# Second attention of a fused block: units at other slots, keys and values stored more compactly

## The chip, the cores and the metric

One core of one Trainium2 chip runs the whole program. The metric is the device time in microseconds (us), the median of three runs. PE is the matrix engine (TensorE), DVE the vector engine, ACT the scalar engine, POOL the GpSimd engine; SP issues most of the DMAs.

## The reference

Eight batches of 112 tokens with 256 features pass four residual blocks, each on a layer norm of `x`, with a context of 375 keys per batch:

```python
x = x + attention0(norm(x), ctx, ctx)      # one head
x = x + experts0(norm(x))                  # 8 experts, top 2, Sinkhorn routing of 20 iterations
x = x + attention1(norm(x), ctx, ctx)      # 16 heads of 16 features, softmax, output projection
x = x + experts1(norm(x))                  # 8 experts, top 2, softmax routing
```

Attention 1 is `softmax(q k^T / 4) v` per head, joined and multiplied with `Wo`.

## The kernel before

**Stages.** `routing(0)` runs the Sinkhorn iterations on DVE, with a small column sum on PE in each. Between these sums PE computes the keys and values of attention 1 ahead of time, in 32 pieces (`piece(n)`, L659: batch `n // 4`; parts 0 and 1 are the keys, parts 2 and 3 the values, and after part 3 a matmul with a negated identity, L681, leaves the low halves of the keys). ACT evicts each piece (L1012 to L1046): `khi`, `klo` in float16, and the values `vst` in float32, padded from 16 to 32 columns per head (16 values, a one, 15 zeros). POOL fills the padding once (L501). For each batch SP then writes four DMAs to DRAM (`kv_out`, L322): the high keys twice, the values, the low keys. A fifth, `kones`, fills the rows of constants once (L384).

**End of `routing(0)`.** PE orders its queue by hand (L703 to L733): pieces up to 27; then, after DVE's mask (L1350), the counts (L708) and the ranks; pieces 28 to 31; four register loads of expert numbers (L725); the inverse permutation (L729), which waits for DVE's one-hot tables (L1380); eight more register loads (L733). From the inverse DVE makes the indices (L1386), POOL gathers the token rows of the 21 tiles (L521), and PE turns them (`turn_x`, L743), two tiles ahead of the experts' first product (`gate_up`, L774). `turn_x` also loads one of the nine registers that are left, behind its transposes (L748). `xThi` and `xTlo`, the turned tiles, lie over `khi`, `klo` and `vst`, so ACT waits for all `kv_out` before `experts(0)` (L1111). PE, too, starts `experts(0)` only when all pieces are evicted (L751). The weights come in chunks of 768 KB through two stage buffers (`chunk_in`, L356), and SP has those of the next phase behind the last `kv_out`.

**Attention 1** (L927 to L948 on PE) runs over batches `b` and, inside, over pairs of heads `h`. In each pair PE issues for two heads the scores of batch `b+1` (L895, for the maximum) and the transposed shifted scores of batch `b` (L906, for the exponent), every second pair also a quarter of the product with the values (L921). DVE takes the maxima (L1526); three banks hold scores, so PE can be at most three heads ahead. ACT takes the exponents (L1142). Everything else of the batches is cut into units, and `UNITS` names the head slot `h` behind which each engine handles a unit, and the batch as a distance from `b`. PE's part is in `unit` (L833), ACT's in L1114, DVE's in its `unit`:

- `xnT1` turns the normalised rows, `q` projects them (L849), POOL splits q in high and low halves (`q_parts`, L486 and L488), `place0` and `place1` spread them over the heads' rows (L857), and `shift0` and `shift1` subtract the maxima (PE L864, DVE L1504).
- `avT` turns the sums, and DVE divides (L1508, L1509); `cat` turns back (L872); `wo` is the projection (L877), and DVE adds twice (L1513, L1516).
- `xnT2` and `logits` (L881) are the next layer's router.

DVE in addition adds the experts' results (`combine`, L1448, L1450) and makes the layer norms (`spread`, L1467 to L1474; POOL's power L477; `normal`, L1483). Units take two banks in turn, so a unit also waits until the one two places earlier has been evicted (`taken`, L814).

SP loads keys (`keys_in`, one DMA of 750 KB, three buffers) and padded values (`values_in`, one of 750 KB, two buffers).

## Time and profile before

| what | us |
| --- | --- |
| median of three runs (lowest, highest) | 649.63 (649.54, 649.86) |
| the profiled execution | 651.96 |
| its span, first to last instruction | 650.2 |
| PE busy in the span | 542.6 (83%) |
| DVE busy | 423.2 (65%) |
| ACT busy | 316.0 (49%) |
| POOL busy | 125.8 (19%) |

The profile is one execution. Busy times are shares of the whole span; what a stage can gain is read from the stage itself. `PEclk` is the granted clock of PE: 1.00 is the upper of its two levels, 0.50 the lower.

### The profile page before, as it was taken

Reading aid. Unit: us, or ns where it says so; the run is one execution under the profiler, and the core shown is the slowest. Engines: PE = TensorE matmul, PEld = TensorE weight load, DVE = VectorE, ACT = ScalarE, POOL = GpSimd, SP = SyncE. Lnnn points to the kernel's source line nnn. Section 1 sums busy time; section 2 is a strip of 40 time slices with the busy share of each in tenths; the row PEclk is TensorE's granted clock in tenths of the full one; section 3 lists DMA queues with packets and bytes.
Section 4 is the critical chain, followed back from the end, with each engine's and each line's share of the span. In section 5 each row is a group of like instructions: output and inputs, shape, how many; then the busy total and the mean of one; then the engine's idle time right before and its main releaser. Section 6 shows DMA issues by size and latency. Waiting matters only on the chain.

```text
span 650.2 us, 13170 instructions
## 1 busy us (share of the span) xinstructions
PE 542.6 (83%) x3993; PEld 369.5 (57%) x3993; DVE 423.2 (65%) x1168; ACT 316.0 (49%) x751; POOL 125.8 (19%) x155
## 2 busy tenths in 40 slices
PE   6987688771999999999997499999988449999990
PEld 5865444441666566666664267767766236666650
DVE  3688555550677688788786477788882346774554
ACT  1456454450788555464554035555564017873320
POOL 4111200004700000000466100111100047102440
PEclk9989655575899999999999558999995559999995
DMA  8645543457554344445463932333331226521116
GB/s 233 203 165 168 210 154 131 161 180 247 161 164 139 110 142 150 142 121 172 139 204 122 222 129 66 110 106 104 97 120 29 88 72 195 129 91 35 57 66 186
DMA packets 35933, 89.77 MB, mean 138 GB/s; under 512 B 4584, under 2 KB 23472, under 8 KB 35840
## 3 DMA queue, kind: packets, MB, share of 16 engines
q1 hardware_dynamic: 31840, 77.94, 38.5%
q0 software_dynamic: 4032, 11.02, 5.8%
q8 instruction: 38, 0.62, 0.4%
q14 instruction: 23, 0.19, 0.1%
HBM read 68.10 MB, written 22.38 MB: 139 GB/s over the span
## 4 chain that ended last, share of the span: by engine, by line
PE 65%; DVE 18%; issue 6%; DMA 6%; ACT 3%; POOL 1%; SPq 1%; POOLq 0%; DVEq 0%; ACTq 0%
PE bank L774 25%; PE bank L797 11%; DVE region L1526 6%; PE bank L785 4%; PE bank L921 2%; PE bank L674 2%; DMA region<-normal_rows,gi 2%; PE bank L849 2%; PE bank L743 2%; PE bank L895 1%; DMA keys<-region 1%; PE bank L877 1%; PE bank L906 1%; PE bank L697 1%; PE bank L598 1%
## 5 line engine op out<-in xcount | busy, mean ns | idle before, releaser
L774 PE MATMUL bank<-whi,region 128*128 x504 | 172.8, 385 | 0.0
L1229 DVE SCALAR_TENSOR_TENSOR wlo<-stage,whi 128x768 f16<-128x768 f32 x96 | 91.3, 958 | 17.0 <-ACT whi L969 16.5
L1090 ACT ACTIVATE sg<-bank 128x256 f32<-128x256 f32 x126 | 48.4, 384 | 104.3 <-PE bank L774 103.8
L774 PE MATMUL bank<-wlo,region 128*128 x252 | 97.1, 385 | 0.0
L1422 DVE SCALAR_TENSOR_TENSOR hh<-bank,sg 128x256 f32<-128x256 f32 x126 | 53.2, 423 | 59.8 <-ACT sg L1090 52.6
L528 POOL DMA_INDIRECT token_results<-region,si x42 | 47.9, 1140 | 209.3 <-DVE region L1436 208.4
L969 ACT ACTIVATE whi<-stage 128x768 f16<-128x768 f32 x96 | 80.5, 847 | 0.1
L1142 ACT ACTIVATE region<-bank 125x336 f32<-125x336 f32 x128 | 54.9, 454 | 47.2 <-PE bank L906 45.6
L774 PEld LDWEIGHTS bank<-whi,region 128*128 128x128 f16 x504 | 50.0, 99 | 48.5 <-issue 3.1
L1526 DVE TENSOR_REDUCE region<-bank 112x1 f32<-112x375 f32 x128 | 65.1, 538 | 9.8 <-PE bank L895 9.1
L797 PE MATMUL bank<-whi,hThi 128*128 x252 | 68.8, 273 | 1.0 <-DVE hTlo L1428 0.8
L797 PE MATMUL bank<-whi,hTlo 128*128 x252 | 68.7, 273 | 0.0
L797 PE MATMUL bank<-wlo,hThi 128*128 x252 | 68.7, 273 | 0.0
L521 POOL DMA_INDIRECT region<-normal_rows,gi x42 | 42.2, 1006 | 103.1 <-DVE gi L1386 91.0
L1428 DVE TENSOR_TENSOR hTlo<-bank,hThi 128x256 f16<-128x256 f32 x126 | 52.3, 415 | 2.3 <-ACT hThi L1097 2.3
L785 PE MATMUL bank<-ident,hh 128*128 128x128 f32 x252 | 48.4, 274 | 1.1 <-DVE hh L1422 0.9
L1097 ACT CAST hThi<-bank 128x256 f16<-128x256 f32 x126 | 47.1, 374 | 3.9 <-PE bank L785 3.9
L895 PE MATMUL bank<-wlo,region 64*112 64x375 f16 x128 | 40.9, 390 | 6.6 <-DVE region L1526 6.6
L785 PEld LDWEIGHTS bank<-ident,hh 128*128 128x128 f32 x252 | 34.0, 141 | 19.0 <-DVE hh L1422 2.8
L906 PE MATMUL bank<-region,wlo 64*125 64x112 f16 x384 | 42.3, 246 | 1.0 <-ACT region L1142 1.0
L1436 DVE SCALAR_TENSOR_TENSOR region<-bank,region 128x256 f32<-128x256 f32 x84 | 34.9, 416 | 2.4 <-PE bank L797 2.3
L774 PEld LDWEIGHTS bank<-wlo,region 128*128 128x128 f16 x252 | 25.0, 99 | 17.2 <-issue 0.8
(234 smaller groups left out, 863.2 us busy)
## 6 DMA issues: line engine op xcount, KB each, us to landing
stage<-in_wst SPq DMA_DIRECT2D x48, 768.0 KB, 4.2
values<-region SPq DMA_DIRECT2D x8, 750.0 KB
wlo<-keys SPq DMA_DIRECT2D x8, 750.0 KB, 11.3
region<-values SPq DMA_DIRECT2D x8, 750.0 KB
keys<-region SPq DMA_DIRECT2D x24, 187.5 KB
whi<-token_results SPq DMA_DIRECT2D x16, 224.0 KB, 5.5
normal_rows<-xn SPq DMA_DIRECT2D x2, 896.0 KB, 6.3
normal_rows<-xn SPq DMA_DIRECT2D x8, 224.0 KB, 3.1
```

The source lines that it names most:

```text
L528: pool.indirect_dma_start(out=y_dram, out_offset=bass.IndirectOffsetOnAxis(ap=si[:, s:s + 1], axis=0), in_=yacc[:, s, :], in_offset=None). ...
L774: last = pe.matmul(pb[par][:, :], st[:, s, k, :], mvg[:, w, ds(off + k * 2 * FC, 2 * FC)], start=(n == 0), stop=(n == 3 * KD - 1))
L785: last = pe.transpose(pb[2 + par][:, k * 128:(k + 1) * 128], hh[:, par, k * 128:(k + 1) * 128], ident[:])
L797: last = pe.matmul(pb[4 + par][:, 0:D], st[:, par, k, :], mvg[:, w, ds(off + KD * 2 * FC + k * D, D)], start=(n == 0), stop=(n == 3 * (FC ...
L906: last = pe.matmul(pb[3 + n % 2][0:KC, j * T:(j + 1) * T], kpk[r:r + 64, b % 3, g, j * KC:(j + 1) * KC], qpk[r:r + 64, b % 3, g, :], start ...
L969: nc.scalar.mul(whi[:, c[0], ds(c[1] * EW + half * (EW // 2), EW // 2)], stage[:, v, half * (EW // 2):(half + 1) * (EW // 2)], WSCALE).the ...
L1090: nc.scalar.activation(sg[:, par, :], pb[par][:, 0:FC], ACT.Silu, scale=1.0 / WSCALE).then_inc(S("silu_ready"), 1)
L1142: nc.scalar.activation(eT[:, n % (2 * HP), :], pb[3 + n % 2][0:KC, 0:NKC * T], ACT.Exp, scale=DK ** -0.5).then_inc(S("e_ready"), 1)
L1229: nc.vector.scalar_tensor_tensor(wlo[:, w, at], stage[:, v, half * (EW // 2):(half + 1) * (EW // 2)], WSCALE, whi[:, w, at], ALU.mult, ALU ...
L1422: nc.vector.scalar_tensor_tensor(hh[:, par, :], pb[par][:, FC:2 * FC], 1.0 / WSCALE, sg[:, par, :], ALU.mult, ALU.mult).then_inc(S("h_read ...
L1428: nc.vector.tensor_tensor(hTlo[:, par, :, :].rearrange("p k n -> p (k n)"), pb[2 + par][:, 0:FC], hThi[:, par, :, :].rearrange("p k n -> p ...
L1526: nc.vector.tensor_reduce(amax[:, half, g, at:at + 1], pb[n % 3][0:T, 0:KEYS], AX.X, ALU.max).then_inc(S("max_ready"), 1)
```

## The change

- The units of attention 1 get other slots: `avT` and `xnT1` move from the pair of heads 4, 5 to 6, 7; `cat` from 6, 7 to 8, 9; `wo` and `q` from 8, 9 to 10, 11, with `wo` first; `shift0` from 10, 11 to 12, 13, ahead of `place0`. Several units can now share a slot. DVE's second `normal` moves from head 15 to 14.
- Values are stored and loaded unpadded (375 KB a batch in place of 750). They land in one buffer `vraw`, and POOL copies them into the padded `vpk` (`widen`), whose padding it fills once.
- The high keys are written once. The load of a batch's keys is four DMAs of 32 and 16 partitions, 562.5 KB; the constant rows go directly into the three key buffers once, in two DMAs of 16 partitions, right behind the keys of batch 0 (1500 KB of writes to DRAM at L384 go away).
- `khi`, `klo` and `vst` now lie over tiles 6 and later of `xThi` and `xTlo`, and ACT's wait for `kv_out` moves to tile 6. The first two weight chunks of the next phase are loaded behind `kv_out(1)` and `kv_out(2)`.
- In `routing(0)` pieces 26 and 27 move behind the ranks, pieces 27 to 31 behind the inverse. Before the inverse three registers are loaded in place of four, behind it none in place of eight; `turn_x` loads the other 18, one a tile, ahead of its wait for the rows. In layer 1 the numbers stay, and only the place in `turn_x` moves.

```diff
-KV_PARTS = 4
+KV_PARTS = 3
...
-READ_FIRST, READ_THEN = 4, 8
+READ_FIRST, READ_THEN = (3, 4), (0, 8)
+
+BEFORE_RANK, BEFORE_INVERSE = 26, 27
+
+SHARED_FROM = 6
...
-UNITS = {0: ("xnT2", -2), 2: ("shift1", 0), 3: ("logits", -2), 4: ("avT", -1), 5: ("xnT1", 2), 7: ("cat", -1),
-         8: ("q", 2), 9: ("wo", -1), 10: ("shift0", 1), 12: ("place0", 2), 14: ("place1", 2)}
+UNITS = {0: (("xnT2", -2),), 2: (("shift1", 0),), 3: (("logits", -2),), 6: (("avT", -1), ("xnT1", 2)), 8: (("cat", -1),),
+         10: (("wo", -1), ("q", 2)), 12: (("shift0", 1), ("place0", 2)), 14: (("place1", 2),)}
...
+def units_here(b, h):
+
+    for name, step in UNITS.get(h, ()):
+        if 0 <= b + step < B and (name, b + step) not in sum(BEFORE.values(), ()):
+            yield name, b + step
...
-        kd_dram = nc.dram_tensor("keys1", [B, 2, 4 * DK, HG * KEYS], F16, kind="Internal").ap()
-        vd_dram = nc.dram_tensor("values1", [B, KC, NKC * HEADS * 2 * DK], F32, kind="Internal").ap()
+        kd_dram = nc.dram_tensor("keys1", [B, 2, 2, DK, HG * KEYS], F16, kind="Internal").ap()
+        vd_dram = nc.dram_tensor("values1", [B, KC, NKC * D], F32, kind="Internal").ap()
...
-        at[0] = 0
+        at[0] = SHARED_FROM * 128
         khi = carve16(128, 2, KD, KEYS)
         klo = carve16(128, 2, KD, KEYS)
-        vst = carve(KC, 2, NKC * HEADS * 2 * DK)
...
+        at[0] = XT // 2 + SHARED_FROM * 128
+        vst = carve(KC, 2, NKC * D)
...
+        vraw = whi[0:KC, 1, 2 * TOPK * B * D:2 * (TOPK * B * D + NKC * D)].bitcast(F32)
...
-                at = kd_dram[b].rearrange("s (w d) (g k) -> w (d g) s k", w=4, k=KEYS)
+                at = kd_dram[b].rearrange("s w d (g k) -> w (d g) s k", k=KEYS)
                 sp.wait_ge(S("kh_sb"), 2 * b + 2)
-                for w in (0, 3):
-                    sp.dma_start(at[w], khi[:, u, :, :]).then_inc(S(f"kv_out{u}"), 16)
+                sp.dma_start(at[0], khi[:, u, :, :]).then_inc(S(f"kv_out{u}"), 16)
...
-                             ).then_inc(S(f"k_in{u}"), 16)
+                for s in range(2):
+                    low = kpk[64 * s:64 * s + 2 * DK, u, :, :].rearrange("p g k -> p (g k)")
+                    sp.dma_start(low, kd_dram[b, s].rearrange("w d n -> (w d) n")).then_inc(S(f"k_in{u}"), 16)
+                    high = kpk[64 * s + 3 * DK:64 * s + 4 * DK, u, :, :].rearrange("p g k -> p (g k)")
+                    sp.dma_start(high, kd_dram[b, s, 0]).then_inc(S(f"k_in{u}"), 16)
...
-                if b >= 2:
-                    sp.wait_ge(S("av_ps"), (b - 1) * QUADS)
-                sp.dma_start(vpk[:, b % 2, :, :].rearrange("p j n -> p (j n)"), vd_dram[b]
-                             ).then_inc(S(f"v_in{b % 2}"), 16)
+                if b:
+                    sp.wait_ge(S("v_sb"), b)
+                sp.dma_start(vraw, vd_dram[b]).then_inc(S("v_in"), 16)
...
-            sp.dma_start(kd_dram.rearrange("b s (w d) n -> w (b s) d n", w=4)[2],
-                         a["kones"].unsqueeze(0).to_broadcast([2 * B, DK, HG * KEYS])).then_inc(S("kones_out"), 16)
...
-
-            with sp.Fori(E // 2, (PHASES[0] + 1) * E // 2) as i:
+                if b in (1, 2):
+                    chunk_in(E + b - 1, b - 1, E + b - 2)
+
+            with sp.Fori(E // 2 + 1, (PHASES[0] + 1) * E // 2) as i:
                 for v in range(2):
                     chunk_in(i * 2 + v, v, i * 2 + v - 1)
             results_in(sp, 0, 0)
             results_in(sp, 0, 1)
-            sp.wait_ge(S("kones_out"), 16)
             for u in range(2):
                 sp.wait_ge(S(f"kv_out{u}"), 16 * KV_PARTS * B // 2)
             keys_in(0)
+            for s in range(2):
+                sp.dma_start(kpk[64 * s + 2 * DK:64 * s + 3 * DK, :, :, :].rearrange("p u g k -> p u (g k)"),
+                             a["kones"].unsqueeze(1).to_broadcast([DK, 3, HG * KEYS])).then_inc(S("kones_in"), 16)
...
+            def widen(b):
+
+                pool.wait_ge(S("v_in"), 16 * (b + 1))
+                if b >= 2:
+                    pool.wait_ge(S("av_ps"), (b - 1) * QUADS)
+                pool.tensor_copy(vpk[:, b % 2, :, :].rearrange("p j (h w) -> p (j h) w", w=2 * DK)[:, :, 0:DK],
+                                 vraw.rearrange("p (n w) -> p n w", w=DK)).then_inc(S("v_sb"), 1)
...
-                    pool.wait_ge(S("la_ready"), B)
-                    g(pool.memset(vst[:], 0.0))
-                    pool.memset(vst[:].rearrange("p u (n w) -> p u n w", w=2 * DK)[:, :, :, DK], 1.0
-                                ).then_inc(S("vst_ready"), 1)
                 else:
                     pool.wait_ge(S("y_acc"), TILES * PHASES[0])
                     pool.memset(amax[:], 0.0).then_inc(S("amax_ready"), 1)
+                    wide = vpk[:].rearrange("p u j (h w) -> p (u j h) w", w=2 * DK)
+                    g(pool.memset(wide[:, :, DK:2 * DK], 0.0))
+                    g(pool.memset(wide[:, :, DK], 1.0))
                     root1(0, 0)
                     q_parts(0)
                     root1(1, 0)
                     q_parts(1)
+                    widen(0)
                     for b in range(B + 2):
                         if b + 2 < B:
                             root1(b + 2, 0)
+                        if b + 1 < B:
+                            widen(b + 1)
+                        if b + 2 < B:
                             q_parts(b + 2)
                         if 0 <= b - 1 < B:
...
-                    for n in range(SINK_ITERS + AHEAD, 4 * B - 4):
+                    for n in range(SINK_ITERS + AHEAD, BEFORE_RANK):
                         piece(n)
...
                 if lay == 0:
-                    for n in range(4 * B - 4, 4 * B):
+                    for n in range(BEFORE_RANK, BEFORE_INVERSE):
                         piece(n)
...
-                for s in range(READ_FIRST):
+                for s in range(READ_FIRST[lay]):
                     pe.reg_load(expert_at[s], te[0:1, s:s + 1])
...
-                for s in range(READ_FIRST, READ_FIRST + READ_THEN):
+                if lay == 0:
+                    for n in range(BEFORE_INVERSE, 4 * B):
+                        piece(n)
+                for s in range(READ_FIRST[lay], READ_FIRST[lay] + READ_THEN[lay]):
                     pe.reg_load(expert_at[s], te[0:1, s:s + 1])
...
                 def turn_x(s):
+                    at = READ_FIRST[lay] + READ_THEN[lay] + s - 2
+                    if s >= 2 and at < TILES:
+                        pe.reg_load(expert_at[at], te[0:1, at:at + 1])
...
                                             yacc[:, s, k * 128:(k + 1) * 128], ident[:])
                     last.then_inc(S("rows_turned"), 1)
-                    at = READ_FIRST + READ_THEN + s - 2
-                    if s >= 2 and at < TILES:
-                        pe.reg_load(expert_at[at], te[0:1, at:at + 1])
...
-                    pe.wait_ge(S(f"k_in{b % 3}"), 16 * (b // 3 + 1))
+                    pe.wait_ge(S(f"k_in{b % 3}"), 64 * (b // 3 + 1))
+                    if b == 0:
+                        pe.wait_ge(S("kones_in"), 32)
...
-                    pe.wait_ge(S(f"v_in{b % 2}"), 16 * (b // 2 + 1))
+                    pe.wait_ge(S("v_sb"), b + 1)
...
-                    if b == 0 and part == 0:
-                        act.wait_ge(S("vst_ready"), 1)
-                    to = vst[:, b % 2, :].rearrange("p (j h w) -> p j h w", j=NKC, w=2 * DK)
                     if part == 0:
...
-                                             pb[6][0:KC, :].rearrange("p (n w) -> p n w", w=DK))
+                        ins = nc.scalar.copy(vst[:, b % 2, 0:2 * D], pb[6][0:KC, :])
...
-                        ins = nc.scalar.copy(to[:, 2, :, 0:DK], pb[7][0:KC, 0:D].rearrange("p (n w) -> p n w", w=DK))
+                        ins = nc.scalar.copy(vst[:, b % 2, 2 * D:3 * D], pb[7][0:KC, 0:D])
...
+                    if lay == 0 and s == SHARED_FROM:
+
+                        for u in range(2):
+                            act.wait_ge(S(f"kv_out{u}"), 16 * KV_PARTS * B // 2)
...
-            for u in range(2):
-                act.wait_ge(S(f"kv_out{u}"), 16 * KV_PARTS * B // 2)
             experts(0)
...
                     if h in (11, 12, 13) and 0 <= b - 1 < B:
                         spread(b - 1, 1, h - 11)
-                    if h == 15 and 0 <= b - 1 < B:
+                    if h == 14 and 0 <= b - 1 < B:
                         normal(b - 1, 1)
```

## Rows read from the trace of the kernel before

**Rows 1.** Stretches; PE, PEld, DVE, ACT, POOL busy (count), PEclk, DMA share, GB/s
```profile
150.00:161.00 11.00, 1.51 (x18) 1.35 (x18) 0.53 (x4) 0.00 (x0) 6.87 (x7) 0.50 0.86 272
422.00:437.00 15.00, 13.54 (x211) 10.38 (x211) 12.95 (x38) 8.71 (x22) 2.08 (x4) 1.00 0.35 104
```

**Rows 2.** The chain of waits, end of routing(0): start, us, what
```profile
134.09 9.45 DMA keys<-region
...
145.05 5.53 issue
150.59 1.15 PE bank L729 x16
...
153.71 8.10 DMA region<-normal_rows,gi
...
167.58 1.29 PE bank L774 x6
```

**Rows 3.** Timeline of the same stretch: start, us, engine, line, operation, [idle before]
```profile
135.22 0.19 DVE L1350 TENSOR_TENSOR msk<-mh 112x64 f16<-112x64 f16 x1
...
136.27 2.65 PE L674 MATMUL bank<-wv,ctT 128*125 128x256 f32 x6
...
139.08 0.53 PE L708 MATMUL bank<-msk,ones 112*112 112x8 f16 x8
```

**Rows 4.** Timeline of routing(1)
```profile
520.10 0.91 PE L708 MATMUL bank<-msk,ones 112*112 112x8 f16 x8 [3.31 <-DVE msk L1350]
...
522.79 0.18 DVE L1363 TENSOR_SCALAR te<-tef 112x21 int32<-112x21 f32 x1
...
525.14 1.29 DVE L1380 TENSOR_TENSOR region<-iota,low 112x1024 f16<-112x1024 f16 x2
```

**Rows 5.** Register loads: ns min/median/max, first and last start
```profile
L748 PEldq TENSOR_LOAD <-te x18: 297/301/311, 163.0 to 552.6; - x18
L733 PEldq TENSOR_LOAD <-te x16: 296/308/1993, 150.7 to 529.0; - x16
L725 PEldq TENSOR_LOAD <-te x8: 301/526/1880, 144.7 to 524.1; - x8
```

**Rows 6.** Timeline, key pieces at the lower and at the upper clock
```profile
133.64 2.84 PE L668 MATMUL bank<-ctT,wk 128*128 128x375 f32 x4 [0.82 <-ACT region L1023]
...
139.95 1.50 PE L668 MATMUL bank<-ctT,wk 128*128 128x375 f32 x4
```

**Rows 7.** The chain of waits, one period of attention 1 apart
```profile
436.77 1.07 PE bank L849 x8
451.86 1.07 PE bank L849 x8
```

**Rows 8.** Timeline of DVE in that period
```profile
437.88 0.39 DVE L1497 TENSOR_TENSOR region<-bank,bq 128x224 f32<-128x224 f32 x1 [1.20 <-PE bank L849]
439.04 0.55 DVE L1526 TENSOR_REDUCE region<-bank 112x1 f32<-112x375 f32 x1 [0.77 <-PE bank L895]
...
443.71 0.40 DVE L1483 TENSOR_SCALAR xn<-x,mv,rstd 112x256 f32<-112x256 f32 x1
...
449.83 1.95 DVE L1526 TENSOR_REDUCE region<-bank 112x1 f32<-112x375 f32 x4
```

**Rows 9.** Timeline of PE, the projection wo
```profile
437.68 1.03 PE L877 MATMUL bank<-wo,region 128*112 128x256 f32 x4
```

**Rows 10.** Timeline of POOL
```profile
71.79 2.66 POOL L501 MEMSET region<- 125x3072 f32 x1 [2.75 <-DVE la L1221]
...
362.97 0.73 POOL L477 TENSOR_TENSOR rstd<-vare,mhalf 112x1 f32<-112x1 f32 x1 [5.54 <-DVE vare L1474]
...
438.34 0.37 POOL L486 CAST region<-region 128x224 f16<-128x224 f32 x1 [5.35 <-DVE region L1497]
```

**Rows 11.** DMA issue of the first keys: KB, us to landing
```profile
wlo<-keys SPq DMA_DIRECT2D x1, 750.0 KB, 6.7
```

**Rows 12.** Timeline of PE, the first scores
```profile
370.70 0.87 PE L895 MATMUL bank<-wlo,region 64*112 64x375 f16 x3
```

More of the change, by code:

```diff
@@ L90, in unit_order @@
         for h in range(HEADS):
-            if h in UNITS and 0 <= b + UNITS[h][1] < B:
-                name, of = UNITS[h][0], b + UNITS[h][1]
-                if (name, of) not in sum(BEFORE.values(), ()):
-                    yield name, of
+            yield from units_here(b, h)
 UNIT_ORDER = list(unit_order())
 UNIT_AT = {unit: at for at, unit in enumerate(UNIT_ORDER)}
-def unit_here(b, h):
-    if h not in UNITS:
-        return None
-    name, of = UNITS[h][0], b + UNITS[h][1]
-    if not 0 <= of < B or (name, of) in sum(BEFORE.values(), ()):
-        return None
-    return name, of
 def build(nc, a):
@@ L271, in build @@
         lower = carve(T, T)
-        at[0] = 0
+        at[0] = SHARED_FROM * 128
         khi = carve16(128, 2, KD, KEYS)
         klo = carve16(128, 2, KD, KEYS)
-        vst = carve(KC, 2, NKC * HEADS * 2 * DK)
+        assert at[0] <= XT // 2, at
+        at[0] = XT // 2 + SHARED_FROM * 128
+        vst = carve(KC, 2, NKC * D)
+        assert at[0] <= XT, at
         at[0] = 0
@@ L946, in _ @@
                     for k in range(2):
-                        if unit_here(b, h + k):
-                            unit(*unit_here(b, h + k))
+                        for name, of in units_here(b, h + k):
+                            unit(name, of)
             routing(1)
@@ L1027, in values @@
                     act.wait_ge(S("vp_ps"), 2 * b + part + 1)
-                    if b == 0 and part == 0:
-                        act.wait_ge(S("vst_ready"), 1)
-                    to = vst[:, b % 2, :].rearrange("p (j h w) -> p j h w", j=NKC, w=2 * DK)
                     if part == 0:
-                        ins = nc.scalar.copy(to[:, 0:2, :, 0:DK].rearrange("p j h w -> p (j h) w"),
-                                             pb[6][0:KC, :].rearrange("p (n w) -> p n w", w=DK))
+                        ins = nc.scalar.copy(vst[:, b % 2, 0:2 * D], pb[6][0:KC, :])
                     else:
-                        ins = nc.scalar.copy(to[:, 2, :, 0:DK], pb[7][0:KC, 0:D].rearrange("p (n w) -> p n w", w=DK))
+                        ins = nc.scalar.copy(vst[:, b % 2, 2 * D:3 * D], pb[7][0:KC, 0:D])
                     ins.then_inc(S("vs_sb"), 1)
@@ L1161, in _ @@
                         av_out(b - 1)
-                    if h and unit_here(b, h - 1):
-                        unit(*unit_here(b, h - 1))
+                    for name, of in units_here(b, h - 1):
+                        unit(name, of)
             routing(1)
@@ L1553, in _ @@
                         normal(b + 2, 0)
-                    if h and unit_here(b, h - 1):
-                        unit(*unit_here(b, h - 1))
+                    for name, of in units_here(b, h - 1):
+                        unit(name, of)
                     if h in (11, 12, 13) and 0 <= b - 1 < B:
                         spread(b - 1, 1, h - 11)
-                    if h == 15 and 0 <= b - 1 < B:
+                    if h == 14 and 0 <= b - 1 < B:
                         normal(b - 1, 1)
```

1 line of the change is left out of this document (removed).

## The prediction

> **What bounds the kernel now.** I read the stretches first, then the chain of waits through the two places that the change touches, then the timeline there. Two stages can give something back; the experts' phases between them keep their instructions.
>
> The first is the end of `routing(0)`. From 145.1 to 161.8 us the chain has hardly any arithmetic in it: 5.53 us in which PE waits for nothing that the profile names, the inverse (1.15 us), and 8.10 us until the second tile's rows have landed [rows 2]. Between 150 and 161 us PE is busy for 1.5 of 11 us and its granted clock is at the lower level, while the DMA engines are 86% busy [rows 1]. The register loads explain the gap: in the quiet phases one takes 0.30 us, here up to 1.9 and 2.0 us [rows 5]. Four stand before the inverse (5.53 / 4 = 1.4 us each), eight between it and the first turned tile.
>
> The second is the loop of attention 1. One period lasts 451.86 - 436.77 = 15.09 us [rows 7]. DVE is busy for 12.95 of 15.00 us and PE for 13.54 [rows 1], so neither fills it: they wait for one another. DVE's waits are 1.20 us for `q` and 0.77 us for the next scores [rows 8], 1.97 us in all, because in the pair of heads 8, 9 PE does a quarter of the values, `q` and `wo` in one piece, and DVE has only two maxima to do meanwhile, 0.5 us each (four in 1.95 us [rows 8]).
>
> **The change, end of routing(0).** All times are on the axis of the profiled execution.
> - *Ranks earlier.* The mask is ready at 135.4, but the counts start at 139.08, behind pieces 26 and 27 [rows 3]. Now only 24 and 25 stand ahead, and they end where piece 26 began, at 136.3 [rows 3].
> - *Inverse.* In `routing(1)` the expert numbers are ready 2.9 us after the counts' start (522.97 - 520.10) and the first one-hot table 5.7 us after (half of the 1.29 us behind 525.14) [rows 4]: here 139.2 and 142.0. PE has the ranks and piece 26 done at about 140.5. Three loads follow: from 0.30 to 1.9 us each [rows 5]; I take 1.0, below today's 1.4, because the high keys and values written beside them are 562.5 KB a batch in place of 1125. The inverse starts at 143.4 (bounds 142.0 and 146.2), ends at 144.6, against 151.7 now.
> - *Pieces behind it.* The gather is issued at once, as now, but PE and ACT first finish pieces 27 to 31, since `experts(0)` waits for their eviction. The two key pieces cost 1.5 us at the upper clock and 2.8 at the lower [rows 6]; the values are eight passes of which six took 2.65 us [rows 3], 3.5 us, or half of that at the upper clock; with about 1 us of identity matmuls it comes to some 4.4 or 7.8 us, and the hand-overs between PE and ACT add an estimated 2.0. Bounds 6.4 and 9.8, taken 8.2. The eight loads are gone from here. The first tile is turned at 152.8 and the second, whose rows have long landed, at 153.3, against 161.86, right behind 153.71 + 8.10 [rows 2]: 8.5 us earlier.
> - *Start of the phase.* From the second tile to the third `gate_up` it now takes 167.58 - 161.86 = 5.7 us [rows 2], most of it at the lower clock. PE is idle for 9 us ahead of it now and would be dense ahead of it afterwards, so I expect part of it at the upper clock: 1.0 us less (bounds 0 and 2.5).
> - *Costs at nothing.* ACT's wait at tile 6: the last `kv_out` is issued at about 153.4, and the longest wait for a key write was 9.45 us [rows 2], so it lands by 162.9; tile 6 is turned after four steps, at about 164, and used two steps later. If that cover is gone it is up to 2 us. The 18 loads inside the phase: nine stand there now at 0.30 us under a full PE [rows 5]. The two weight chunks (1.5 MB) are moved ahead of six `kv_out` on SP's queue, whose DMAs shrink by 3.4 MB; the key eviction waits for `kv_out` two batches back, which was felt once only (9.45 us in the chain [rows 2]) and should go. POOL's fill of 2.66 us [rows 10] lay beside other work.
>
> Sum: 8.5 + 1.0 = 9.5 us, bounds 4 and 14.
>
> **The change, attention 1.**
> - *Units.* DVE has 15.09 - 1.97 = 13.1 us of work in a period, PE 13.54 / 15 x 15.09 = 13.6, the new floor. In the new order the wait for `q` behind the values is gone. DVE waits in the pair 10, 11: PE needs about 0.7 us for the pair and up to 1.03 for `wo` [rows 9], DVE has 1.0 us of maxima and is itself some tenths behind: 0.5. `q` then takes 1.07 us [rows 7] against 0.9 us of adds for `wo`: 0.2. `normal` at head 14 has one maximum (0.5 us) in place of two to cover the trip of the variance through POOL, about 0.8 us: 0.3. Together 1.0 in place of 1.97, a period of 14.1; I take 14.15, 0.95 us less. Batches 1 to 5 have the whole of it, 4.7 us; batches 0 and 6, which lack part of the units, 0.3 together. Sum 5.0. Bounds: 0 if DVE's chain sets the period anyway, and 1.5 a period, 10, if PE never waits; by the waits that I can name, 1 to 8.
> - *Widening.* 768 elements a partition. POOL's cast of 224 took 0.37 us, its fill of 3072 took 2.66 [rows 10]: between 0.7 and 1.3 us each. It runs behind POOL's power for head 3 and is needed a whole period later; `q_parts` comes at head 11. Nothing waits. The filling of `vpk` (half of 3072 columns, about 1.3 us) fits into the 5.54 us for which POOL waits before its first power [rows 10].
> - *First keys.* They landed 6.7 us after their issue at 358.9 [rows 11], at 365.6, and the first scores run at 370.70 [rows 12]: 5.1 us of slack. Now 562.5 KB of keys and 576 KB of constants must land, 1.5 times the bytes: 6.7 x 1.5 = 10.2 us, plus about 1.5 for four or five more issues, against 11.8 us to go. I take no loss; bounds 0 and 3.
>
> The Trainium skill (SBUF — State Buffer, Door 1: The DMA port swizzle) speaks against narrow DMAs: 16 neighbouring partitions reach four of 16 ports. By its figures the six DMAs take an estimated 9.4 us after the results, still about 370, so the sum would be the same. No row here shows a 16-partition DMA.
> - Later keys have a period each to land, and fewer bytes.
>
> Total 9.5 + 5.0 = 14.5 us. The profiled execution took 651.96, 1.7 more than its span and 2.3 above the median; taken off the median, 649.63 - 14.5 = **635.1**.
>
> **The rivals.**
> - *A: the loop gives nothing.* DVE's chain through `wo`, `normal` and the power sets the period, or POOL's copy holds DVE up. For: DVE is 86% busy, and the copy runs beside `normal` of head 4 (0.40 us [rows 8]), which both wait for the same power. Against: 1.97 us of waiting are plain. It gives 1 us in place of 5: 639. Chance 0.17.
>
> The Trainium skill (SBUF — State Buffer, Who interferes with whom) has the rule: a DVE instruction with two SBUF inputs, or in a two-port mode, excludes a POOL instruction that reads SBUF, and the later one waits for the whole of the other. No such pair stands side by side in the trace of before.
> - *B: the pieces become the bound.* At the lower clock and with slow loads the end of routing gives 5 in place of 9.5: 639.6. For: the clock there was mostly at the lower level. Chance 0.15. A and B together: 643.6, 0.05.
> - *C: slower, by the clock.* The trace has the clock at the lower level in stretches in which PE waits. If the new slots leave PE such a pause early in attention 1, the work of a period there, 13.6 us, is stretched by what the key pieces show, 2.84 / 1.50 = 1.9, to 25.7 us: 11 us lost a period. It decides from the second such period on; with three, 635.1 + 5 + 33 = 673, with two about 660. Against: PE gets denser. Chance 0.03.
> - *D: the edits don't do it.* "Results ahead of keys": the first two results are ahead in both kernels, so that part changes nothing. That all of it is hidden, within 0.2% (1.3 us, about what a measurement of this kernel can tell from no change), has 0.02.
>
> **How the numbers follow.** The forecast has 0.58, with 630 to 639 as its own range from the bounds of its terms; A, B and both reach to 643.6. The range 629.5 to 642.5 leaves out half of the double failure, C, D and a tail of the forecast. Faster 0.95, same 0.02, slower 0.03.
>
> **What would show it.** Counts at 136.3; inverse near 143.4; three loads near 1 us before it and none behind; the first turned tile near 153; weights for the next phase not loaded near 151; a period of 14.15 us with DVE waiting at `wo`, not at `q`; POOL's copy under 1.3 us. Wrong would be: ACT waiting for DMA at tile 6, first scores later than 12.8 us behind the first results' issue, or a period still at 15.

## The result, and the profile after

The changed kernel took 624.48 us in the median (623.51 to 626.07), against 649.75 (649.54 to 652.59) for the kernel before in the same comparison: a ratio of 0.9604 (0.957 to 0.9638), 25.3 us less. A run more than 1.5% above the fastest of its kernel counts as slow and is left out of medians and ratios; that is one run below, of e6. The forecast was 14.5 less, with 629.5 as the lower end of its range. The sign was right, the size was not.

The profiled execution after took 623.51, with a span of 621.4; the one before had a span of 650.2, so this pair differs by 28.8. It shows where:

| from ... to | before | after | gain | forecast |
| --- | --- | --- | --- | --- |
| start ... mask (DVE) | 135.22 | 133.70 | 1.5 | 0 |
| mask ... inverse | 15.37 | 5.70 | 9.7 | 7.2 |
| inverse ... second tile turned | 11.27 | 10.66 | 0.6 | 1.4 |
| second tile ... third `gate_up` | 5.72 | 5.66 | 0.1 | 1.0 |
| third `gate_up` ... first scores | 203.12 | 203.23 | -0.1 | 0 |
| first scores ... first `wo` | 36.78 | 33.88 | 2.9 | 0.3 |
| first ... fifth `wo` (four periods) | 60.39 | 55.78 | 4.6 | 4.7 |
| fifth ... sixth `wo` | 12.98 | 12.97 | 0 | 0 |
| sixth `wo` ... inverse of `routing(1)` | 45.03 | 36.42 | 8.6 | 0 |
| inverse of `routing(1)` ... end | 124.3 | 123.4 | 0.9 | 0 |

The first row lies ahead of the change and is no gain of it: in an unedited repetition of the changed kernel (e11 below) the mask came at 135.49. The forecast of 4.7 was for five periods, batches 1 to 5; four have the gain.

The stretches of the kernel after. Those of the end of `routing(0)` and of one period of attention 1 answer to [rows 1]:

```profile
140.00:151.00 11.00, 8.74 (x31) 5.12 (x30) 1.02 (x6) 5.12 (x12) 7.67 (x8) 0.66 0.54 136
150.00:161.00 11.00, 10.72 (x56) 6.31 (x57) 6.38 (x15) 7.56 (x19) 8.38 (x9) 0.84 0.60 173
407.00:422.00 15.00, 14.54 (x218) 11.60 (x218) 13.97 (x41) 9.29 (x24) 2.86 (x5) 1.00 0.28 76
```

From 150 to 161 us PE is busy for 10.72 of 11 us, where it was 1.51, and the DMA engines for 0.60 in place of 0.86. In the period DVE is busy for 13.97 of 15 us, PE for 14.54: both are nearly full.

The chain of waits in the same stretch (start, us, what), which answers to [rows 2]:

```profile
133.95 0.59 PE bank L725 x8
...
138.65 0.70 DVE region L1400
...
139.40 1.28 PE bank L746 x16
140.68 1.05 PE bank L691 x2
...
142.79 2.84 PE bank L685 x4
145.63 1.68 PE bank L691 x4
...
148.21 1.03 issue
149.23 0.43 PE bank L766 x2
...
150.72 2.74 PE bank L794 x6
...
155.72 1.29 PE bank L794 x6
```

The counts run 0.25 us behind the mask, the inverse right behind DVE's one-hot table (L1400), and then PE works off the pieces (L691, L685). No DMA and no register load is on the chain until the first tile is turned at 149.23; ahead of that stand 1.03 us of "issue". In this profile the pieces set the stretch, but only just: the second tile waits another 0.41 us for its rows. In the repetition (e11) PE works off the pieces sooner, and the gather ends the stretch:

```profile
144.44 7.47 DMA region<-normal_rows,gi
151.95 0.44 PE bank L766 x2
```

The second tile is turned 10.78 us behind the inverse there (141.17), against 10.66 here: pieces and gather end together.

The register loads (ns, min/median/max) before the inverse and in `turn_x`, which answer to [rows 5]:

```profile
L742 PEldq TENSOR_LOAD <-te x7: 302/308/496, 136.5 to 496.2; - x7
L760 PEldq TENSOR_LOAD <-te x27: 297/300/1293, 151.1 to 524.0; - x27
```

The three before the inverse took 0.31, 0.32 and 0.50 us (in the repetition one of them 1.45, and the inverse came 5.68 us behind the mask all the same). One of the 27 in `turn_x` took 1.29 us, at 151.1, in the middle of the gather.

The chain again, `wo` and `q` one period apart, and DVE's timeline in that period, which answer to [rows 7, 8, 9]:

```profile
406.78 1.09 PE bank L897 x4
407.86 0.88 PE bank L869 x8
...
420.72 1.09 PE bank L897 x4
```

```profile
407.90 0.42 DVE L1533 TENSOR_TENSOR region<-bank,bo 112x256 f32<-112x256 f32 x1 [0.32 <-PE bank L897]
...
411.39 0.55 DVE L1546 TENSOR_REDUCE region<-bank 112x1 f32<-112x375 f32 x1 [0.21 <-PE bank L917]
...
416.96 0.65 DVE L1503 TENSOR_SCALAR xnb<-x,mv,rstd 112x256 f32<-112x256 f32 x1
```

The period is 420.72 - 406.78 = 13.94 us. DVE's waits are 0.32 us for `wo` and 0.21 for the scores, 0.53 in place of 1.97. The last row is `normal` of the next batch's `xnb`: 0.65 us, where it took 0.40 before [rows 8]. Beside it lies POOL's widening:

```profile
416.14 0.55 POOL L483 TENSOR_TENSOR rstd<-vare,mhalf 112x1 f32<-112x1 f32 x1 [4.33 <-DVE vare L1494]
416.64 0.82 POOL L501 COPY region<-whi 125x768 f32<-125x768 f32 x1
```

### The profile page after: what moved, and what is told of

Its sections match the earlier page's. It is cut to its first block, busy times and chain, and to the rows that moved or that the text cites. A ratio compares the mean times of both kernels' runs of the same rounds, so it can differ in the third digit from the quotient of the medians.

```text
span 621.4 us, 13187 instructions
## 1 busy us (share of the span) xinstructions
PE 526.2 (85%) x3993; PEld 358.6 (58%) x3993; DVE 424.6 (68%) x1168; ACT 317.1 (51%) x751; POOL 129.2 (21%) x163
## 4 chain that ended last, share of the span: by engine, by line
PE 71%; DVE 15%; issue 5%; ACT 3%; DMA 3%; POOL 1%; SPq 0%; DVEq 0%; POOLq 0%; ACTq 0%
PE bank L794 26%; PE bank L817 12%; PE bank L805 4%; DVE region L1546 3%; PE bank L943 3%; PE bank L917 3%; PE bank L928 2%; PE bank L691 2%; PE bank L766 2%; PE bank L897 2%; PE bank L869 1%; PE bank L877 1%; PE bank L615 1%; PE bank L714 1%; DMA whi<-token_results 1%
## 5 line engine op out<-in xcount | busy, mean ns | idle before, releaser
L928 PE MATMUL bank<-region,wlo 64*125 64x112 f16 x384 | 40.5, 235 | 0.9 <-DVE region L1524 0.8
## 6 DMA issues: line engine op xcount, KB each, us to landing
keys<-region SPq DMA_DIRECT2D x16, 187.5 KB
wlo<-keys SPq DMA_DIRECT2D x16, 187.5 KB, 4.1
```

Source lines behind the costliest of these rows:

```text
L928: last = pe.matmul(pb[3 + n % 2][0:KC, j * T:(j + 1) * T], kpk[r:r + 64, b % 3, g, j * KC:(j + 1) * KC], qpk[r:r + 64, b % 3, g, :], start ...
```

## The experiments

The kernel before had medians of 650.41, 650.07 and 650.08 us beside these runs (11 to 13 runs, 646.1 to 653.0), so medians compare to about 1 us, and marks of single profiles to about 2.

Three explanations stood against one another. **Moves**: the gain is what was moved on PE and DVE (slots, pieces, loads), and its parts add up. **Clock**: a part of it is PE's granted clock at the end of attention 1, which the old order lost. **Traffic**: at the end of `routing(0)` the DMA traffic decides, and the moves on PE need it smaller. Each expectation says which of them it weighs. There is one profile of each kernel, but two of the changed kernel and of e8.

### e1: the slots alone

```diff
 kernel before
-UNITS = {0: ("xnT2", -2), ..., 8: ("q", 2), 9: ("wo", -1), ...}
+UNITS = {0: (("xnT2", -2),), ..., 10: (("wo", -1), ("q", 2)), ...}
-                    if h == 15 and 0 <= b - 1 < B:
+                    if h == 14 and 0 <= b - 1 < B:
                         normal(b - 1, 1)
```

> The kernel before with the new slots of the units and normal at head 14, nothing else. Theory 1 (slots and clock): the whole gain of attention 1 comes from the slots: a period of 13.9 us in place of 15.09, batch 0 some 2 us shorter, and PE's clock stays at the upper level through most of batch 7, which is worth some 8 us behind the loop: 632 to 635 us. Theory 2 (the slots only shorten the period; batch 0 and the stretch behind the loop were shortened by the lighter transfers): 642 to 644 us, with the clock falling at the start of batch 7 as before.

631.71 us (630.65 to 632.88), ratio 0.9729 (0.968 to 0.9778): 18.7 less. The period is 13.70 us, batch 0 (first scores to first `wo`) 33.62, and the sixth `wo` to the inverse of `routing(1)` 35.53 in place of 45.03. Four periods give 5.6 of it; the 9.5 at the end are the larger part, and the waits of [rows 8] don't contain them. The slots alone are worth 15.09 - 13.70 = 1.39 us a period, 0.24 more than in the changed kernel (e8 shows why). The time is just under the forecast of the clock.

### e2: the changed kernel with the old slots

```diff
 changed kernel
-UNITS = {..., 6: (("avT", -1), ("xnT1", 2)), 8: (("cat", -1),), 10: (("wo", -1), ("q", 2)), 12: (("shift0", 1), ...), ...}
+UNITS = {..., 4: (("avT", -1),), 5: (("xnT1", 2),), 7: (("cat", -1),), 8: (("q", 2),), 9: (("wo", -1),), ...}
-                    if h == 14 and 0 <= b - 1 < B:
+                    if h == 15 and 0 <= b - 1 < B:
```

> The changed kernel with the old slots and normal at head 15. Theory 1 (slots and clock): it loses all that attention 1 gained, 15 to 17 us, and keeps the gain of the end of routing(0): 638 to 642 us, period 15.1 us, clock down at the start of batch 7. Theory 2 (lighter transfers did half of it): 631 to 634 us.

635.36 us (634.59 to 640.32), ratio 0.9806 (0.9744 to 0.9868): 15.0 less than before, between the two forecasts. The period is 15.34 (0.25 more than before: `normal` takes 0.65 us beside POOL's copy here too), and yet the end of attention takes 38.08, not 45.03. Slots alone 18.7, everything else 15.0: together 33.7, 8 more than both at once (25.7). One gain is counted twice, and the windows of 6 us from the sixth `wo` on show it. Kernel before:

```profile
480.85:486.85 6.00, 4.63 (x66) 3.38 (x66) 4.63 (x15) 3.03 (x8) 0.55 (x1) 1.00 0.29 91
486.85:492.85 6.00, 6.00 (x73) 4.83 (x73) 1.23 (x4) 2.82 (x7) 0.00 (x0) 0.50 0.13 38
492.85:498.85 6.00, 5.60 (x48) 3.49 (x48) 0.68 (x2) 1.83 (x5) 0.00 (x0) 0.50 0.01 3
```

Changed kernel with the old slots:

```profile
470.61:476.61 6.00, 4.63 (x65) 3.37 (x65) 4.63 (x15) 3.04 (x8) 0.55 (x1) 1.00 0.02 4
476.61:482.61 6.00, 5.25 (x93) 4.02 (x96) 1.88 (x6) 3.61 (x9) 0.00 (x0) 1.00 0.13 38
482.61:488.61 6.00, 4.46 (x94) 3.17 (x94) 2.01 (x8) 3.42 (x9) 0.55 (x1) 1.00 0.06 16
```

Both have the same slots. In the first window the clock is at its upper level in both and PE is equally busy (4.63 of 6 us). Before, it then falls to the lower level and PE is full (6.00, 5.60 of 6); here it stays at 1.00 and PE has room. The end of attention takes 45.03 - 38.08 = 6.95 us less. The two also differ in their transfers (a DMA share of 0.29 and 0.02 in the first window), so that this pair alone doesn't prove the clock; e3 has the transfers of the kernel before.

### e3: the kernel before with more work at the end

```diff
 kernel before
+REPEAT_FROM = 104
...
-                for j in range(NKC):
+                for j in (range(NKC) if n < REPEAT_FROM else (0, 1, 2, 0, 1, 2)):
                     last = pe.matmul(pb[3 + n % 2][0:KC, j * T:(j + 1) * T],
```

The shifted scores of the last 24 heads are computed twice, 72 matmuls more, and nothing is taken away.

> The kernel before, in which the shifted scores are computed twice from head 8 of batch 6 on (24 heads, 72 more matmuls of 112 columns, some 3.5 us of added PE work at the upper clock). Theory 1 (the clock is what made batches 7 and 8 shorter): the denser PE holds the upper clock through batch 7, which gives back about 8 us: 643 to 647 us. Rival (the order of the units made them shorter, whatever the clock): the added work only costs, 651 to 654 us. If the clock still falls at the start of batch 7, it tells nothing on the clock's worth.

644.90 us (643.31 to 647.90), ratio 0.9923 (0.9898 to 0.9948): 5.5 us less for more work. The windows from its sixth `wo` (480.34) on:

```profile
486.34:492.34 6.00, 5.74 (x105) 4.78 (x104) 1.89 (x6) 3.39 (x10) 0.00 (x0) 1.00 0.14 41
492.34:498.34 6.00, 5.62 (x102) 4.37 (x102) 2.02 (x8) 3.07 (x10) 0.55 (x1) 1.00 0.01 3
498.34:504.34 6.00, 3.33 (x40) 2.40 (x39) 0.85 (x3) 1.86 (x5) 0.00 (x0) 0.92 0.14 38
```

The clock stays at 1.00 until 503.4 us, 23 us behind the sixth `wo` in place of 6, and the end takes 39.46 us, 5.57 less. The explanation by the clock holds, and its rival (651 to 654 us) doesn't. In all ten profiles with the new slots, e1 among them, the clock stays up for 16.6 to 19.8 us behind the sixth `wo`, and the end takes 35.2 to 36.4 us. With the old slots it fell after 6.0 (before) and 7.1 us (e5), and after 21.9 (e2) and 23.0 (e3).

### e4: the register loads as before

```diff
 changed kernel
-READ_FIRST, READ_THEN = (3, 4), (0, 8)
+READ_FIRST, READ_THEN = (4, 4), (8, 8)
```

> The changed kernel with four register loads before the inverse and eight behind it, as before the change (nine stay in turn_x). If the loads are slow because of the DMA traffic, and the lighter traffic has made them quick: 0.3 to 0.5 us each, the fourth hidden by the one-hot tables, the eight add 2 to 3 us: 626.5 to 628 us. If a load in this place is slow by itself (1.1 us as before the change): 9 to 10 us more, 633 to 635 us.

631.07 us (629.61 to 632.68), ratio 0.9707 (0.9658 to 0.9756), 6.6 us above the changed kernel and between the two forecasts. The four before the inverse stay short (0.30 to 0.50 us); the eight behind it took 0.48 to 1.85 us each in the gather's traffic (a DMA share of about 0.8), and two tiles are turned only at the end of them. So a load is slow where the traffic is, and the forecast for that had its price too low. Timeline of PE:

```profile
150.44 0.48 PE L698 MATMUL bank<-region,nid 128*128 128x375 f16 x2
158.12 1.09 PE L766 MATMUL bank<-ident,region 128*128 128x128 f32 x4 [7.19 <-issue]
```

### e5: the order of pieces and loads alone

```diff
 kernel before
-READ_FIRST, READ_THEN = 4, 8
+READ_FIRST, READ_THEN = (3, 4), (0, 8)
+BEFORE_RANK, BEFORE_INVERSE = 26, 27
...
+                    for n in range(BEFORE_INVERSE, 4 * B):
+                        piece(n)
```

> The kernel before with the order of the pieces (26 ahead of the counts, one between counts and inverse, the rest behind) and of the register loads (three ahead of the inverse, the rest inside the turning loop) of the kernel after, and nothing of the compact keys and values. The changed kernel's routing(0) gained 11.3 us from counts to the second turned tile. Theory order (what was moved on TensorE carries it, whatever lies on the queues): the counts start within 0.5 us of the mask, the inverse 7 to 10 us behind the mask with loads of about 1 us each instead of 0.31, the first scores 5 to 9 us earlier than in the kernel before, time 641 to 646 us. Theory traffic (the gain needs the smaller stores and the weights issued earlier): the gather's tiles or the late weight chunks come last again, the first scores at most 3 us earlier, time 647 to 651 us.

654.73 us (650.38 to 658.42, ten runs), ratio 1.0075 (1.0041 to 1.0109): **slower** by 4.7. Neither explanation gave that. The inverse comes 6.1 us behind the mask, although the three loads ahead of it took 0.90, 0.97 and 1.22 us; the first tile is turned at 150.70, and then everything stands. The chain of waits:

```profile
149.68 1.50 SPq L331
...
151.23 14.95 DMA keys<-region
...
166.25 0.38 ACT region L1079
...
167.29 2.74 PE bank L778 x6
```

The last store of keys is issued at 151.23, between the gather's DMAs, and takes 14.95 us; ACT's wait for it (15.65 us) stands ahead of the first tile here. In the kernel before that store was issued at 148.77, and at 161.40, when the first tile was turned, ACT no longer waited for it. What was moved on PE made the first tile earlier and the last store later.

### e6: the bytes of the stores as before

```diff
 changed kernel
-KV_PARTS = 3
+KV_PARTS = 5
...
                 sp.dma_start(at[0], khi[:, u, :, :]).then_inc(S(f"kv_out{u}"), 16)
+                more = kd_more[b].rearrange("s w d (g k) -> w (d g) s k", k=KEYS)
+                sp.dma_start(more[0], khi[:, u, :, :]).then_inc(S(f"kv_out{u}"), 16)
...
                 sp.dma_start(vd_dram[b], vst[:, u, :]).then_inc(S(f"kv_out{u}"), 16)
+                sp.dma_start(vd_more[b], vst[:, u, :]).then_inc(S(f"kv_out{u}"), 16)
```

> The changed kernel with each batch's high keys and values stored a second time into tensors that nobody reads, so that a batch stores as many bytes as in the kernel before; everything else is as changed. Theory traffic: register loads ahead of the inverse back from 0.31 to about 1 us each (+2 us), the gather's tile and the wait for stores ahead of the shared tile later (+1 to +4), time 627 to 631 us. Theory order: the stores have landed or do not matter by then, loads within 0.5 us each, time within 1.5 us of the changed kernel's 624.5.

636.90 us (634.19 to 638.84, three runs; a fourth took 645.56), ratio 0.9806 (0.9735 to 0.9877): 12.4 above the changed kernel, and 6 above the upper end of what traffic was to cost. The wait at tile 6, with the tiles ahead of it as cover, is on the chain again:

```profile
159.45 14.16 DMA keys<-region
...
173.70 0.38 ACT region L1102
```

A store takes 14.16 us; ACT waits 5.86 us. PE waited 2.55 us for the second tile's rows, and the clock rose in batch 0 only 25.6 us behind the first scores (20.3 in the changed kernel), which makes that batch 36.10 us in place of 33.88.

### e7: the wait at tile 0

```diff
 changed kernel
-                    if lay == 0 and s == SHARED_FROM:
+                    if lay == 0 and s == 0:
```

> The changed kernel with ScalarE's wait for the stores of keys and values ahead of its first gated tile instead of ahead of tile 6. Theory wait matters: the last stores are issued at about 149.2 us and land about 5 us later, so the first gated tile's activation starts at about 154 to 155 instead of about 151, and the chain of all turned tiles is 3 to 5 us later: 627.5 to 630 us. Theory landed: the compact stores of the last batch are there before the first gated tile, time within 1 us of 624.5.

634.29 us (632.01 to 635.73), ratio 0.9773 (0.972 to 0.9826): 9.8 above the changed kernel, more than twice the 3 to 5 expected.

```profile
151.29 8.36 DMA keys<-region
...
159.75 0.38 ACT region L1097
...
160.78 2.74 PE bank L794 x6
```

The last store takes 8.36 us with compact stores, not about 5; ACT waits 8.48 us, and PE with it.

### e8: the widening elsewhere

```diff
 changed kernel, POOL and DVE
-                        if b + 1 < B:
-                            widen(b + 1)
                         if b + 2 < B:
                             q_parts(b + 2)
+                        if b + 1 < B:
+                            widen(b + 1)
...
-                    if h == 14 and 0 <= b - 1 < B:
+                    if h == 15 and 0 <= b - 1 < B:
```

> The changed kernel with GpSimd's widening of the next batch's values put behind its parts of q, and the second half of the normalization of x back in the slot of head 15. Theory port: the widening lies beside VectorE's normalization in every period now (0.65 us instead of 0.40), so the period of a batch goes from 13.94 to about 13.7 us and the time to 622.5 to 623.5 us. Theory cover: the widening now ends later than the values are wanted or collides with another operation of VectorE, period 13.9 to 14.3 us, time 624.5 to 627 us.

623.22 us (620.77 to 624.77), ratio 0.9609 (0.956 to 0.9658). The period is 13.70 us, and `normal` is back. Changed kernel, then e8 (ns, min/median/max):

```profile
L1503 DVE TENSOR_SCALAR xnb<-x,mv,rstd x8: 404/646/653, 352.1 to 444.9; 112x256 f32<-112x256 f32 x8
```

```profile
L1503 DVE TENSOR_SCALAR xnb<-x,mv,rstd x8: 404/406/415, 351.6 to 443.5; 112x256 f32<-112x256 f32 x8
```

0.646 - 0.406 = 0.24 us a period is exactly 13.94 - 13.70. The widening costs DVE that much where it lies beside `normal`. The other half of the edit, the second `normal` at head 15, isn't the cause: e1 has it at head 14 and no copy, with 0.41 us for `xnb` and the same period of 13.70. In e8 the copy lies beside L1524 instead, which takes 0.62 us with it and without it.

How much DVE loses depends on how far into the copy `normal` starts. In e10 and in e6 they once start together; here e10:

```profile
383.22 0.94 DVE L1501 TENSOR_SCALAR xnb<-x,mv,rstd 112x256 f32<-112x256 f32 x1
```

```profile
383.20 0.82 POOL L499 COPY region<-whi 125x768 f32<-125x768 f32 x1 [0.25 <-DMA whi<-values]
```

In every such pair of the changed kernel and of e2, e4, e6, e7, e9, e10 and e11 `normal` ends 0.14 to 0.16 us behind the copy's end.

### e9: the pieces ahead, as before

```diff
 changed kernel
-BEFORE_RANK, BEFORE_INVERSE = 26, 27
+BEFORE_RANK, BEFORE_INVERSE = 28, 32
```

> The changed kernel with the pieces in the order of the kernel before (up to 27 ahead of the counts, 28 to 31 between ranks and inverse), everything else as changed: compact stores, few loads, ScalarE's wait at tile 6. Theory order: with the stores out of the way it is the place of the pieces that carries the gain of routing(0); the counts start 3 to 4 us behind the mask, the inverse 8 to 11 us behind it instead of 5.7, the second turned tile some 10 us behind the inverse, so first scores 3 to 5 us later and 627 to 630 us. Theory compaction: the pieces only fill the wait for the gather, the inverse is at most 2 us later, 624 to 626 us.

626.22 us (623.33 to 628.63), ratio 0.9618 (0.958 to 0.9655). In the medians the order is worth 1.8 us, but the intervals overlap, so that it isn't shown to be worth anything beside the rest of the change. The inverse is 14.35 us behind the mask, later than either explanation gave, but the second tile is turned 5.93 us behind it: its rows take 2.75 us, with a DMA share of 0.34 from 150 to 161 us in place of 0.60. The chain:

```profile
143.59 1.30 DVE region L1400 x2
144.89 4.54 issue
149.43 1.15 PE bank L746 x16
...
152.56 2.75 DMA region<-normal_rows,gi
...
155.36 0.69 PE bank L766 x2
```

The 4.54 us are the three register loads, up to 1.92 us each, beside the last stores. With the pieces behind the inverse, the loads come before those stores.

### e10: the weights late, as before

```diff
 changed kernel
-                if b in (1, 2):
-                    chunk_in(E + b - 1, b - 1, E + b - 2)
-            with sp.Fori(E // 2 + 1, (PHASES[0] + 1) * E // 2) as i:
+            with sp.Fori(E // 2, (PHASES[0] + 1) * E // 2) as i:
```

> The changed kernel with the first two weight chunks of the next phase issued behind the last stores of keys and values, as in the kernel before. Theory weights: 1.5 MB then share the DMA engines with the gather and the last stores, so the stores land past ScalarE's wait at tile 6 or the gather's tiles come later, and the weights are split later: 626 to 630 us. Theory none: the chunks are wanted so late that their place does not matter, 623.5 to 625.5 us.

630.41 us (626.52 to 632.81), ratio 0.9678 (0.9632 to 0.9724): 6.0 above the changed kernel. The chain, then the timeline of ACT:

```profile
151.80 10.43 DMA stage<-in_wst
```

```profile
162.25 0.84 ACT L989 ACTIVATE whi<-stage 128x768 f16<-128x768 f32 x1 [3.72 <-DMA stage<-in_wst]
```

ACT splits the weights for the next phase, and waits 3.72 us for them with the eviction of the tiles queued behind. Batch 0 also takes 36.01 us, with the clock up 25.4 us behind the first scores.

### e11 and e12: the changed kernel and e8, again

> The changed kernel itself, unedited, on the chip and beside the runs of the last four experiments, as their common level: 623 to 626 us. Its runs spread by 2.5 us in the first comparison; if its mean granted clock differs between runs, the time should fall with it by about 2 us for each 0.01, as the runs of the kernel before show in both (646.1 us at 0.858, 651.6 us at 0.840).

> The kernel with the widening behind the parts of q and the second half of the normalization at head 15, unedited, beside the changed kernel on one chip. Theory port: six periods of 0.25 us each, 1.3 to 1.8 us less than the changed kernel in the medians, 622 to 623.5 us. Theory chance: the first difference of 1.3 us was the spread of the clock pattern, and the two agree within 0.5 us.

The changed kernel: 624.42 us (623.13 to 625.71, six runs), ratio 0.9601 (0.9574 to 0.9627). Its time didn't follow the mean clock of a run: 624.10 at 0.861, 625.71 at 0.863, 624.78 at 0.874. e8 again: 622.41 (621.87 to 625.38, six runs), ratio 0.9583 (0.9554 to 0.9613), period 13.69. Twice it was below the changed kernel, by 1.3 and 2.0 us, and the mechanism was seen in the profile, but the intervals of the ratios overlap: the gain in time is likely, not shown.

## Why the prediction was right or wrong

**Counts and inverse: right in direction, 2.5 us too small.** Counts right behind the mask, as said. The inverse was expected 8.0 us behind it and came 5.70. The three loads were taken at 1.0 us and took 0.31 to 0.50, but that is not the term that failed: in e5 they took 0.90 to 1.22, and the inverse still came 6.09 behind the mask. The term is PE's own work ahead of them: ranks and piece 26 were to end 4.2 us behind the counts' start, at 140.5; they ended 2.0 us behind it, at about 136, before the expert numbers were there (136.5). So the loads lay under DVE's one-hot tables, which the prediction itself had at 5.7 us behind the counts (5.35 measured, 139.30 - 133.95). A part of this is luck with the clock: it was at its upper level there. In e12, with the same code in this place, it was at the lower one, PE needed 3.6 us, and the inverse came 6.77 us behind the mask.

**Pieces behind it: right.** 8.2 us expected between the inverse's end and the first tile, 149.23 - 140.68 = 8.55 measured. That the second tile's rows had "long landed" was wrong: PE waited 0.41 us for them, 1.90 in the repetition. **The start of the phase** was to gain 1.0 and gained nothing: the first `gate_up` ran at the lower clock again (2.74 us for six, at 150.72). From the mask to the third `gate_up` the stage gave 10.3 us of 9.5 forecast: here the errors cancel.

**Costs at nothing: one right, one wrong, and one cover mis-sized.** ACT's wait at tile 6 costs nothing, as said; the store takes 8.4 us (e7), near the 9.45 taken. But "up to 2 us" if that cover is gone was wrong: with the old bytes ACT waits 5.86 us at tile 6 (e6), and a wait at tile 0 costs 9.8 us of time (e7). The move of the two weight chunks was put at nothing and is worth 6.0 us (e10): the prediction asked what their DMAs do to the queue, not when ACT wants the data.

**The sum was the wrong form.** Parts of `routing(0)` were priced one after the other. Undone singly, from the changed kernel, they cost 1.8 (pieces), 6.6 (loads), 6.0 (weights), 9.8 (wait) and 12.4 (stores), 37 us for a stage that gained about 10 (some 2 of the 6.0 and of the 12.4 fell in batch 0); the move on PE made alone costs 4.7 (e5). They are conditions of one another: the pieces can be late only if the stores are short and waited for at tile 6, and `vst` fits behind tile 6 in its half of the buffer only unpadded (1536 of 1920 columns; padded it has 3072).

**Attention's period: right in number, by two errors.** 14.15 expected, 13.94 measured, DVE waiting at `wo` and not at `q`. The slots alone are worth 1.39 us a period (e1), not 0.95, with waits of 0.53 us left, not 1.0; POOL's copy, put at nothing, takes 0.24 back. Four periods have the gain, not five. The copy took 0.82 us, within 0.7 to 1.3.

Rival A's hold-up by the copy is there, but small. `normal`, which started at 416.96 beside a copy that ends at 417.46, ended at 417.61, and in e10 it took 0.94 us. The Trainium skill (SBUF — State Buffer, Who interferes with whom) says that a VectorE instruction in a two-port mode and a GpSimd instruction exclude each other entirely. By that rule, if `normal` is in such a mode and its 0.40 us counted from the copy's end, it would end at an estimated 417.86 (417.46 and its own 0.40). The traces agree with it on the pair and on the wait, as far as POOL's spans can be trusted: the end follows the copy's by 0.15 us whether `normal` starts 0.02 or 0.32 us into it. They don't agree with the 0.40 behind the copy; what the other 0.25 us are, no row shows. The prediction's "no such pair stands side by side in the trace of before" was wrong. POOL's power of [rows 10] took 0.73 us, in place of 0.55, beside DVE's `combine` with its inputs in SBUF (362.80 to 363.28), and at the start of the program the same form as `normal` was held for 2.11 us beside POOL's writes:

```profile
6.21 2.11 DVE L1193 TENSOR_SCALAR xnb<-x,mv,rstd 112x256 f32<-112x256 f32 x1 [0.45 <-POOL rstd L472]
```

```profile
6.25 1.92 POOL L461 IOTA iota<- 112x1024 f16 x1
```

These rows would have given rival A its price.

**Batches 0, 7 and 8: the step that failed.** "Batches 0 and 6, which lack part of the units, 0.3 together": batch 0 gave 2.9 us and the stretch behind the sixth `wo` 8.6, which stood nowhere in the sum. Most of the 8.6 is the clock: 5.6 in e3, with more work, and up to 7 in e2, with equal slots; about 1.7 is left for the slots (38.08 to 36.42). Batch 0 gained by both: before, e2 and e3, with the old slots, the clock rose 24 us behind the first scores, and the batch took 36.8 to 37.0 us. With the new slots, kernels whose clock rose for good 20 to 22 us behind them took 33.6 to 34.3 us, and those at 25.4 and 25.6 (e10, e6) took 36.0 and 36.1. How the 2.9 us divide isn't shown. Rival C knew that the clock multiplies PE's work by 1.9 and asked only whether the change would lose it. The kernel before was already losing it, at 486.8, and the prediction read no window there: the period of [rows 7] at a clock of 1.00 was taken for the whole of attention.

**First keys: right.** The first scores come 12.89 us behind the first results' issue (346.06 to 358.95), as in the kernel before (357.92 to 370.70, 12.78). By the letter that is just over the 12.8 named as the limit, but no DMA is waited for there. The constants' DMAs of 16 partitions, issued from 348.83 on, took 8.3 us, to about 357.5: the cover was nearly used up.

**What stays open.** Why the clock fell at 486.8 in the kernel before and not in e2, with PE busy for the same 4.63 of 6 us ahead of it, was not settled; e5, with the old slots too, fell 7.1 us behind its sixth `wo`. The kernel before has one profile, so how often it falls there isn't known either. In ten profiles with the new slots it never fell before 16.6 us. That more work keeps it up, and what that brings, is shown (e3).

## What to carry to other kernels

Read the granted clock over a whole stage before pricing one period of it: a stretch at the lower level is a loss that the change can end, as well as one that it can cause, and a change that only closes gaps may bring it back. Look through the whole trace, its first microseconds too, for the pair of instructions that a rule speaks of before calling its cost nothing. Where several moves meet at one point with transfers near their deadline, don't add their prices: ask for each transfer when its data is wanted and what else is in flight then, and count a move as worth something only with its conditions (here, the order of pieces and loads was 5 us slower alone, and undoing the loads inside the whole cost 6.6). Trust a "costs nothing" only as far as its cover is measured.

## What the runs showed of the hardware

- A register load on PE's queue takes 0.30 us in quiet stretches and under a full PE, and up to 1.9 us beside stores or a gather: three of them held PE for 4.54 us beside the last stores (e9), eight took 0.48 to 1.85 us each beside the gather (e4). In the changed kernel the three before the inverse took 0.31 to 0.50 us, once 1.45.
- A key store of 187.5 KB took 8.36 us among the gather's DMAs (e7), 14.16 and 14.95 us with the old amount of stores beside it (e6, e5).
- POOL's strided copy of 125 x 768 float32 took 0.82 us and stretched a VectorE `tensor_scalar` of 112 x 256 from 0.40 to 0.65 us, or to 0.94 when the two started together (e10, e6); each time it ended 0.14 to 0.16 us behind the copy. It left the instruction L1524, with one input in PSUM, at 0.62 us (e8).
- 72 matmuls more made the kernel 5.5 us faster (e3), with PE's clock at its upper level for 23 us in place of 6.
